# Corner weights, grid weights and decay read from one PSUM bank

### What is the reference?

```
q_feat  = bilinear_sample(image, grid of 32 x 32 points)      # 1024 tokens, 4 corner pixels each
queries = q_feat @ W_q.T
h       = gelu(layer_norm(q_feat @ W_o1 + b_o1))
off     = (h @ W_o2 + b_o2) * 4                               # 8 offsets per token
sampled = bilinear_sample(image, ref + off)                   # 8 points per token, 4 corners each
out     = attention of each token over its 8 sampled points
h       = concat(cls, out)
h       = h + rwkv_block(layernorm(h))    # k, v, r; a recurrence over the tokens with a decay; feed-forward
h       = h + moe_block(layernorm(h))     # one of 32 experts per token
```

### Which lines change?

The tensor `mix` of 512 values a partition becomes `tables`, the same PSUM bank. Its first 256 values are the corner weights of one image (before: of two). The next 32 are a copy of the grid weights and one more is a copy of `decay[:, 0:1]`. `grid_corners` and the scan of `running_max` read these copies in place of the columns in SBUF. Since there is room for one image's corner weights only, they are written by a step of its own, `commit_mix`, after the last tile of the image before has been weighed: at slot 14 for the second image of a pair and at slot 30 for the first image of the next.

```
+T_GRID = 4 * TILES * HEADS
+T_DECAY = T_GRID + 4 * TILES
+MIX_AT = (30, 14)
-        mix = ctx.enter_context(nc.psum_tensor("mix", [P, 2, TILES, HEADS, 4], F32))
+        tables = ctx.enter_context(nc.psum_tensor("tables", [P, 512], F32))
+        mix = tables[:, 0:4 * TILES * HEADS].rearrange("p (t h q) -> p t h q", t=TILES, h=HEADS)
+        grid_wt = tables[:, T_GRID:T_GRID + 4 * TILES]
+        decay_row = tables[:, T_DECAY:T_DECAY + 1]
...
                 step(dve.tensor_scalar(decay[:, 1:2], v_sb[:, V_U:V_U + 1], 1.0 / SEQ, None, ALU.mult))
+                step(dve.tensor_copy(decay_row, decay[:, 0:1]))
...
             def grid_corners(it, b):
-                wt = s_sb[:, S_GW:S_GW + 4 * TILES].unsqueeze(2).broadcast_to([P, 4 * TILES, C])
+                wt = grid_wt.unsqueeze(2).broadcast_to([P, 4 * TILES, C])
                 dve.tensor_tensor(px, px, wt, ALU.mult).then_inc(grid_weighed.sem, 1)
...
                 dve.tensor_scalar(index[:, b, :], corner[:, :, 0], image_base[:, 0:1], None,
                                   ALU.add).then_inc(index_ready.sem, 1)
-                wt = mix[:, b, :, :, :].rearrange("p t h (y x) -> p (t h) y x", y=2)
+                dve.wait_ge(index_ready.sem, index_ready.at(it, b + 1))
+                step(dve.tensor_scalar(image_base[:, :], image_base[:, :], float(IMAGE_ROWS), None, ALU.add))
+
+            def commit_mix(it, b):
+
+                dve.wait_ge(weighted.sem, weighted.at(it, TILES * b))
+                wt = mix.rearrange("p t h (y x) -> p (t h) y x", y=2)
                 for y in range(2):
                     ins = dve.tensor_tensor(wt[:, :, y, :], sides[:, :, :, 0].rearrange("p s n -> p n s"),
                                             sides[:, y, :, 1].unsqueeze(2).broadcast_to([P, TILES * HEADS, 2]),
                                             ALU.mult)
                 ins.then_inc(mix_ready.sem, 1)
-                dve.wait_ge(index_ready.sem, index_ready.at(it, b + 1))
-                step(dve.tensor_scalar(image_base[:, :], image_base[:, :], float(IMAGE_ROWS), None, ALU.add))
...
-                wt = mix[:, b, t, :, :].rearrange("p (j e) q -> p j e q", e=2)
+                wt = mix[:, t, :, :].rearrange("p (j e) q -> p j e q", e=2)
...
-                step(dve.tensor_tensor_scan(state_o[:, 1:NQ + 1], decay[:, 0:1].broadcast_to([P, NQ]), xc[:, :],
+                step(dve.tensor_tensor_scan(state_o[:, 1:NQ + 1], decay_row.broadcast_to([P, NQ]), xc[:, :],
                                             state_o[:, 0:1], ALU.add, ALU.max))
...
+                    if samples_in(it) and j == MIX_AT[1]:
+                        commit_mix(it, 1)
+                    if "q0" in parts and j == MIX_AT[0]:
+                        commit_mix(it + 1, 0)
...
             dve.wait_ge(shapes_loaded.sem, 16)
+            step(dve.tensor_copy(grid_wt, s_sb[:, S_GW:S_GW + 4 * TILES]))
...
                     commit_points(0, 0)
+                    commit_mix(0, 0)
                     fold_weights()
```

### Where does the old version spend its time?

How to read it: one execution, slowest core, us unless ns; L and a number is a source line. 1 busy time by engine, 2 the same in 40 slices (tenths; PEclk the granted TensorE clock), 3 DMA queues, 4 the chain that set the end, 5 groups by cost and what they waited for, 6 DMA issues and landing times.

```text
span 3729.2 us, 33872 instructions
## 1 busy us (share of the span) xinstructions
PE 2549.7 (68%) x10680; PEld 1648.7 (44%) x10680; DVE 2323.3 (62%) x3092; ACT 1343.0 (36%) x2326; POOL 2145.8 (58%) x2052
## 2 busy tenths in 40 slices
PE   2556767676586757758676675757667675776788
PEld 2434445444454445434444443434445443444443
DVE  3655767575576757657675666757657675666661
ACT  1323333343333324323342333324333342433364
POOL 5564666566476656656566475646657566566600
PEclk6778888888798888879887897878878888888899
DMA  4232323323233232322323232222322323232300
GB/s 142 75 96 72 96 84 89 88 87 100 74 88 92 87 91 86 98 80 79 93 84 98 72 103 77 85 86 86 94 85 82 92 85 98 81 86 82 84 10 11
DMA packets 139226, 314.68 MB, mean 84 GB/s; under 512 B 68912, under 2 KB 69296, under 8 KB 134960
## 3 DMA queue, kind: packets, MB, share of 16 engines
q0 software_dynamic: 98304, 268.57, 25.0%
q1 hardware_dynamic: 40880, 45.58, 3.7%
HBM read 305.62 MB, written 8.40 MB: 84 GB/s over the span
## 4 chain that ended last, share of the span: by engine, by line
DVE 35%; another core or an unknown queue 31%; PE 16%; issue 12%; ACT 5%; DVEq 0%; DMA 0%; ACTq 0%; SPq 0%
DVE weighed L1044 8%; PE work_ps L472 5%; DVE scores L1079 4%; PE points_ps L513 3%; DVE products L1072 3%; DVE scores L1059 3%; DVE products L1056 2%; PE work_ps L494 2%; PE work_ps L573 2%; PE kv_ps L525 1%; PE work_ps L603 1%; DVE state_p L1117 1%; DVE state_q L1114 1%; DVE state_o L1104 1%
## 5 line engine op out<-in xcount | busy, mean ns | idle before, releaser
L457 POOL DMA_INDIRECT gathered<-pixels,index x2048 | 2145.6, 1048 | 1401.4 <-DVE weighed L1044 732.0
L707 ACT ACTIVATE sampled_t<-points_ps 128x512 f32<-128x512 f32 x256 | 153.3, 599 | 1456.8 <-remote 858.2
L525 PE MATMUL kv_ps<-kv_sb,sampled_t 128*128 128x256 f32 x2048 | 513.0, 405 | 206.9 <-issue 166.9
L513 PE MATMUL points_ps<-c_sb,weighed 128*128 128x128 f32 x4096 | 540.4, 289 | 139.7 <-DVE weighed L1044 126.4
L513 PEld LDWEIGHTS points_ps<-c_sb,weighed 128*128 128x128 f32 x4096 | 503.9, 151 | 253.6 <-DVE weighed L1044 162.1
L1044 DVE TENSOR_TENSOR weighed<-gathered,mix 128x1024 f32<-128x1024 f32 x512 | 600.2, 1213 | 8.2 <-remote 6.5
L525 PEld LDWEIGHTS kv_ps<-kv_sb,sampled_t 128*128 128x128 f32 x2048 | 407.0, 203 | 305.9 <-issue 199.2
L1056 DVE TENSOR_TENSOR products<-kv_ps,queries 128x1024 f32<-128x1024 f32 x128 | 156.1, 1219 | 448.2 <-remote 417.8
L472 PE MATMUL work_ps<-hn,w_sb 128*128 128x512 f32 x544 | 316.1, 705 | 159.5 <-ACT wide L772 106.6
L1072 DVE TENSOR_TENSOR products<-kv_ps,probs 128x1024 f32<-128x1024 f32 x128 | 156.2, 1220 | 368.1 <-ACT probs L712 350.3
L603 PE MATMUL work_ps<-nm,w_sb 128*128 128x512 f32 x544 | 283.0, 602 | 8.3 <-DVE xm L1207 6.0
(11 more groups left out here) (167 smaller groups left out, 3308.9 us busy)
## 6 DMA issues: line engine op xcount, KB each, us to landing
grid_px<-grid SPq DMA_DIRECT2D x32, 1024.0 KB
gathered<-pixels,index POOLq DMA_INDIRECT x2048
out<-rm SPq DMA_DIRECT2D x32, 256.0 KB
w_sb<-weights SPq DMA_DIRECT2D x1, 1984.0 KB, 8.9
moe_hidden<-consts SPq DMA_DIRECT2D x1, 512.0 KB, 9.8
attended<-cls SPq DMA_DIRECT2D x1, 512.0 KB, 11.5
c_sb<-consts SPq DMA_DIRECT2D x1, 192.0 KB, 5.1
w_sb<-weights SPq DMA_DIRECT2D x1, 192.0 KB, 5.1
```

The costliest lines, as they stand in the source:

```text
L457: pool.indirect_dma_start(gathered[:, n % RING, k * PATCH:(k + 1) * PATCH], None, pixels, bass.IndirectOffsetOnAxis(ap=index[:, n // TILES ...
L513: mm = pe.matmul(points_ps[:, j * P:(j + 1) * P], weighed[:, n % 2, at:at + 2 * C], ident, is_transpose=True, start=(q == 0), stop=(q == 3))
L525: mm = pe.matmul(kv_ps[:, 2 * (n % 2) + j // 2, (j % 2) * 2 * P:(j % 2 + 1) * 2 * P], sampled_t[:, n % 2, j, :], kv_sb[:, :], start=True, ...
```

### How fast was the old version?

| | |
|---|---|
| median of the runs | 2934.29 us |
| span of the profiled execution | 3729.2 us |
| mean granted PE clock in it | 0.841 |
| POOL busy | 2145.8 us, 58% |
| PE busy | 2549.7 us, 68% |
| DVE busy | 2323.3 us, 62% |
| ACT busy | 1343.0 us, 36% |
| DMA engines busy, gathers | 25.0% |

### What happened to the run time?

Faster: a run takes 0.98% less time than it did.

The changed kernel takes 2903.28 us (median of 4 runs) against 2932.99 us for the kernel before (4 runs). The ratio is 0.9902, 95% interval 0.9887 to 0.9916: some 29 us or 1.0% faster. A second comparison, on another chip, gave 0.9901 (0.9886 to 0.9916). The forecast was a gain of 64.5 us, to 2870 us. The time lies in the stated range, but 35 of the 64.5 us did not come.

What follows compares the result with a forecast made beforehand. The prediction took POOL's stream of indirect DMAs to bound the runs: 44.5 us saved at the grid step plus 20.0 at the scan, 64.5 off 2934.3, gave 2870 us, with a range from 2857 to 2926.

Steps and rivals of the forecast that it cites:

- What bounds the kernel: POOL's stream of 2048 indirect DMAs sets the time of the runs, with hardly any waiting; 2934.3 us median.
- its 2968 us: POOL's stream without waits, 2786 us, plus 181.8 us after the last DMA; 1.2% above the median.
- the grid's term: DMAs under 31 of 32 grid steps fall to 0.95 us each, saving 44.5 us on POOL.
- The scan's term: One DMA more done per turn at the scan, 16 times 1.25 us: 20.0 us, bounds 12 and 32.
- the moved write: Corner weights written at slots 30 and 14: nothing on the path; without POOL's cover, 3 to 6 us.
- The mechanism of the gain: DVE instructions with two SBUF tensors hold up a DMA's start, those with one in PSUM don't; 64.5 us saved.
- POOL is not the bound: Rival: the chain weigh, transpose, copy, project, score binds the runs; no change, 2934 us within 6, chance 0.14.
- the scan's SBUF initial value still holds: Rival: the scan's initial value in SBUF still holds the DMA; only 44.5 us count, 2890 us; within part's 0.19.
- it doesn't do what it says: Rival: one PSUM operand might not free the DMA when `grid_px` is updated in place; counted in no change's 0.14.
- Slower: Rival: writing corner weights between weighings at slots 14 and 30 delays DVE by 23 us, to 2957 us; chance 0.07.
- The profiled span near 3729: In the profile after, shorter DMAs become longer POOL waits, so the span stays near 3729 us, within 40 us.

Runs made afterwards that it cites:

- before_again: The kernel before, unchanged, profiled a second time; profiled span 2936.2 us, no ratio timed.
- mix_only: The changed kernel with grid step and scan reading SBUF again, leaving only the corner weights' half bank and later writing; 1.0048 of the kernel before.
- shift_grid_only: The changed kernel with the scan reading SBUF again, plus an unused reduction of about 0.95 us just ahead of the scan; 0.9979 of the kernel before.
- grid_only: The changed kernel with the scan reading SBUF again, so only the grid step reads PSUM; 0.9921 of the kernel before.
- mix_at_31_15: The changed kernel with the corner weights written one slot later, at slots 31 and 15; 0.9877 of the kernel before.
- after_again: The changed kernel, unchanged, timed and profiled once more on another chip; 0.9901 of the kernel before.

### Why was the prediction right and wrong?

*What bounds the kernel: right.* From a profile in which POOL was 58% busy the prediction read that POOL's stream sets the time of the runs, by adding up its pieces; its 2968 us were 1.2% too high, and the excess was a warning. Against `before_again` 26 us of it were DMAs lengthened by where the pauses had put them, and the part after the last DMA was 16 us longer in that profile (181.8 against 165.4); left out were 5 us of steps (619.4 against 614) and 4.6 of waits.

*Where the 35 us went: 7 to the grid's term, 14 to the scan's, 14 to the moved write.*

*The mechanism of the gain: right.* DVE instructions with two SBUF tensors hold a DMA's start and those with one in PSUM don't, grid step and scan included; their durations don't change. The rivals "POOL is not the bound", "the scan's SBUF initial value still holds" and "it doesn't do what it says" are ruled out by the table and the timelines. "Slower" was right in one thing, that the moved write isn't free, but not by its mechanism: POOL waits for DVE no longer than before (3.0 us in `mix_only`, 4.6 in `before_again`).

*The grid's term: 44.5 us said.* In unpaused profiles 34.3 (`before_again`) and 37 (`mix_only`); by the runs 37. Off by a fifth.

*The scan's term: 20.0 us said, with bounds of 12 and 32.* 6 to 7 measured. This is one of the two steps that failed, and its bounds as well: I varied where the follower meets a DMA and took for granted where the scan does, from sixteen rows that all agreed. In unpaused profiles the DMA starts from 0.10 us before the scan to 0.04 behind it, where the paused profile had 0.23 behind it, so the scan holds a DMA for 0.9 us and not 1.9, and with the scan out of the way the next DMA meets the follower in some turns and passes it in others. I take it that the weighing ahead of the scan starts when its gathers have landed (DVE waits 331.3 us for that in `before_again`, where the paused profile had 0.3), and so ties DVE to POOL's beat; that is argued from the rows and not shown by a run. shift_grid_only restores the first distance and with it the 19 us, and that is shown.

*The moved write: "nothing on the path" said, 3 to 6 us without cover.* 14 us in the runs: the other step that failed, and as large as the scan's. I looked for someone who waits for it. Nobody does. What it moves is where the DVE instructions behind it stand between two DMAs. For 7 us this is shown: they are lost beside the sums of the recurrence at slot 14, in `mix_only`, `grid_only` and the change alike (93.6 to 93.7 us against 86.63), and they are back in mix_at_31_15, where the write comes behind the sums. For the other 7 it is argued only, from the constant last column: the profile of `mix_only` has 4 us more in POOL's DMAs, spread over other places, and two profiles of one kernel differ by 11.

*The profiled span near 3729: wrong.* The pauses did not return in any of thirteen further profiles; what made them stays open.

*The Trainium skill.* The Trainium skill, "VectorE: DVE Perf Modes", in its section on the TRN2 errata, gives a PSUM source 120 fixed cycles and an SBUF source 58; at its 0.96 GHz each of the 49 PSUM readers would be dearer by an estimated 65 ns. They are not: the grid step takes 2279 ns against 2296 in `before_again`, the scan 2344 against 2347. The Trainium skill, "SBUF — State Buffer", in "SBUF: two separate sides", has the lock held for the whole instruction by whoever comes first. Where DVE comes first the trace agrees: the DMA stays until the instruction is over. Where POOL comes first it doesn't: at 1125.59 us in `before_again` the scan starts 0.10 us behind a DMA of 0.95 us and takes 2.35 us, like the one at 2810.01 us that has no DMA beside it; by that rule it would stand still for most of the DMA.

### What carries over to other kernels?

If one engine's stream fills the run, an instruction elsewhere costs what it takes from that stream, and a wait table won't show it: compare the shortest and the mean duration of the bounding instruction, and see which instructions lie beside the long ones. An instruction that is only moved counts as well: it shifts those behind it against that stream. Before sizing such a term, check that the profiled span is that of the runs; if not, profile again, and give a term that hangs on a distance between two streams the bounds from zero to its worst distance, however constant it looks. Long vector instructions with two SBUF tensors beside POOL's indirect DMAs are better cut in two (2.0% by itself here, 4.0% together with the change), or one operand is put in PSUM.

### What did the runs show of the hardware?

An indirect DMA of 128 offsets costs POOL 0.95 us and 0.30 us to the next. If it starts while a DVE instruction with two SBUF tensors is running, it ends 0.82 us after that instruction's end, 0.75 us after that of a scan. If it starts shortly behind the instruction's start it can still get through: behind that of the scan's follower by up to 0.10 us. DVE is held by it hardly at all: the follower takes 1.28 us with no DMA beside it (2812.40 us in `before_again`, after the last one) and beside a held one, and up to 1.35 us (in `after_again`) beside one that gets through. A scan with one tensor and the broadcast operand in PSUM frees the DMA though its initial value is a column in SBUF. And the same kernel's profiles differ by 12 us of span (2906.4 and 2894.1), 11 of it in POOL's DMAs (2090.3 and 2079.3).
